# A four-stage layer on eight cores: feed-forward activations turned by DMA instead of by TensorE

**Profiler page.** One profiled execution on the slowest core, in us unless ns is written; L12 is line 12 of the kernel. 1 busy time (PEld: TensorE's weight loads), 2 busy tenths in 40 slices (PEclk: granted clock), 3 DMA queues, 4 the chain that ended last, 5 costly groups with the idle time before them and its releaser, 6 DMA issues.

```text
span 1819.3 us, 31367 instructions; the slowest of 8 cores (1808.0 to 1819.3 us)
## 1 busy us (share of the span) xinstructions
PE 1613.8 (89%) x11044; PEld 929.0 (51%) x11044; DVE 1189.7 (65%) x2119; ACT 1003.4 (55%) x1360; POOL 231.2 (13%) x244
## 2 busy tenths in 40 slices
PE   2497878756899999999997999999889999999998
PEld 2265555443444444454555666666534545444444
DVE  4276788767767676767643555554666677776773
ACT  4386777765445454545445666666445545454543
POOL 1000100000121111111100111111111111111110
PEclk9688998787999999999998999999899999999999
DMA  9997466745049001010112211211210101011000
GB/s 173 254 300 240 152 201 187 207 144 173 25 79 177 36 35 45 26 47 24 47 44 64 71 71 71 71 71 71 95 58 24 47 24 47 27 44 37 34 24 24
DMA packets 57992, 163.33 MB, mean 90 GB/s; under 512 B 5856, under 2 KB 6112, under 8 KB 57840
## 3 DMA queue, kind: packets, MB, share of 16 engines
q1 hardware_dynamic: 46064, 132.49, 22.2%
q0 software_dynamic: 11776, 28.84, 8.0%
HBM read 147.16 MB, written 31.46 MB: 98 GB/s over the span
## 4 chain that ended last, share of the span: by engine, by line
PE 70%; DVE 12%; DMA 7%; issue 5%; ACT 3%; SPq 1%; POOL 1%; DVEq 0%; ACTq 0%; POOLq 0%
PE pb L665 24%; PE pb L652 23%; PE pb L720 5%; DMA warena<-wr_t 3%; PE pbf L761 2%; DMA w<-w_t 2%; PE pbf L641 2%; DVE sa L1321 2%; PE pbf L779 2%; PE pb L761 2%; PE pb L641 1%; PE pb L779 1%; PE pb L512 1%; PE pb L554 1%; PE pb L745 1%
## 5 line engine op out<-in xcount | busy, mean ns | idle before, releaser
L652 PE MATMUL pb<-w,xqT 128*128 128x512 fp8e4 x2048 | 471.4, 381 | 7.3 <-DVE hbuf L1481 4.4
L665 PE MATMUL pb<-w,hqT 128*128 128x512 fp8e4 x2048 | 452.0, 379 | 0.0
L665 PEld LDWEIGHTS pb<-w,hqT 128*128 128x128 bf16 x2048 | 199.0, 98 | 234.4
L652 PEld LDWEIGHTS pb<-w,xqT 128*128 128x128 bf16 x2048 | 196.0, 98 | 223.5 <-issue 13.1
L1062 ACT ACTIVATE hbuf<-hbuf 128x1024 f32<-128x1024 f32 x128 | 134.6, 1051 | 144.6 <-DVE hbuf L1481 141.0
L1056 ACT ACTIVATE hqT<-pb,cst 128x1024 bf16<-128x1024 f16 x64 | 71.3, 1114 | 174.1 <-PE pb L641 174.1
L1067 ACT ACTIVATE sqjunk<-hbuf 128x1024 bf16<-128x1024 f32 x128 | 135.0, 1055 | 9.6 <-ACT hbuf L1062 1.1
L1481 DVE SCALAR_TENSOR_TENSOR hbuf<-pb,warena 128x512 f32<-128x512 f32 x128 | 93.9, 747 | 65.5 <-PE pb L652 62.6
L1481 DVE SCALAR_TENSOR_TENSOR hbuf<-pb,fx,b1r 128x512 f32<-128x512 f32 x128 | 93.9, 747 | 63.7 <-PE pb L652 61.1
L720 PE MATMUL pb<-xnT,warena 128*128 128x256 bf16 x1024 | 119.4, 276 | 4.2 <-ACT kT L1122 4.2
L720 PEld LDWEIGHTS pb<-xnT,warena 128*128 128x128 bf16 x1024 | 99.9, 99 | 17.3 <-issue 4.4
(11 more groups left out here) (245 smaller groups left out, 2502.4 us busy)
## 6 DMA issues: line engine op xcount, KB each, us to landing
w<-w_t SPq DMA_DIRECT2D x32, 1024.0 KB, 12.9
xt<-r_hbm SPq DMA_DIRECT2D x53, 512.0 KB, 4.0
w<-w_t SPq DMA_DIRECT2D x34, 512.0 KB, 7.7
r_hbm<-xt SPq DMA_DIRECT2D x25, 512.0 KB, 2.6
stage<-w_t SPq DMA_DIRECT2D x22, 512.0 KB, 6.8
y<-xt SPq DMA_DIRECT2D x16, 512.0 KB, 2.9
r_hbm<-xt POOLq DMA_DIRECT2D x8, 512.0 KB, 5.6
xt<-x POOLq DMA_DIRECT2D x8, 512.0 KB, 10.2
```

Of the source, the lines that this page charges most:

```text
L652: m = e.matmul(pb[cb % 4][:], xqT[:, 128 * ic:128 * ic + 128], W8[:, 4096 * cb + 512 * ic:4096 * cb + 512 * ic + 512], start=(ic == 0), st ...
L665: m = e.matmul(pb[4 + oh][:], hqT[:, 128 * hc:128 * hc + 128], W8[:, o:o + 512], start=(hc == 0), stop=(hc == 31))
```

**Starting point.**

| what | value |
|---|---|
| median of 3 runs | 1821.04 us (1817.19 to 1839.97) |
| the profiled execution: its own time | 1820.37 us |
| the profiled execution: its span | 1819.3 us |
| PE busy | 1613.8 us (89%) |
| DVE busy | 1189.7 us (65%) |
| ACT busy | 1003.4 us (55%) |
| POOL busy | 231.2 us (13%) |
| matmuls of the hidden blocks (L652), 2048 | 471.4 us busy |
| matmuls of the output blocks (L665), 2048 | 452.0 us busy |
| DMA, all queues | 163.33 MB, mean 90 GB/s |

**Task.**

```
x = x + attn_a(layernorm(x))       # gated linear recurrence
x = x + ffn(layernorm(x))          # feed-forward 0
x = x + attn_b(layernorm(x))       # kernelized linear attention, matrices Wq, Wk, Wv, Wo
x = x + ffn(layernorm(x))          # feed-forward 1, same weights

def bitlinear(x, w, b):            # w1: 4096 x 1024, w2: 1024 x 4096
    xn = rmsnorm(x)
    xq = round(xn * s), s = 127 / max|xn| per token        # whole numbers
    wq = round(w / mean|w|) in -1, 0, 1
    return (xq @ wq.T) * scales + b
def ffn(x): return bitlinear(gelu(bitlinear(x, w1, b1)), w2, b2)
```

**Patch.** The 16-bit whole numbers in `xq16` and `hq16` are no longer turned by TensorE. ScalarE takes the offset away and writes them back in place as bf16 (`x_whole`, and `h_whole` for each quarter of the hidden values). SyncE then issues a transposing DMA from SBUF to SBUF (`x_turn`, 128x1024; `h_turn`, one per quarter, 128x1024 each), and TensorE waits for the DMA's semaphore. `xqT` gets a second buffer; the identity and TensorE's transposes of these stages go. SyncE's program interleaves the turns with the loads and stores of the residual rows. GpSimd issues the second attention's matrices as 32 DMAs of 128 rows, three per tile from tile 2 on. The junk output of the squares becomes fp8.

```diff
+    hb, b2r, yb, xq16, hq16, hqT = g["hbuf"], g["b2r"], g["yb"], g["xq16"], g["hq16"], g["hqT"]
+    xqT = (g["xqT0"], g["xqT1"])
+    xqb, hqb = xq16[:].bitcast(BF16), hq16[:].bitcast(BF16)
-    pth = (pb[6][:].bitcast(F16), pbf[:].bitcast(F16))
...
             if gg == 8:
+                x_turn(e, 0)
 
+    def x_turn(e, n):
+        e.wait_ge(S["a_xc"], n + 1)
+        if n % 16 > 1:
+            e.wait_ge(S["p_m1"], 8 * n - 8)
+        e.dma_start_transpose(out=xqT[n % 2][:].rearrange("p (a t) -> p a t", t=128),
+                              in_=xqb).then_inc(S["d_xt"], 16)
+
+    def h_turn(e, n, j):
+        e.wait_ge(S["a_hc"], 4 * n + j + 1)
+        if j < 3 and n % 16:
+            e.wait_ge(S["p_hb"], 3 * n - 2 + j)
+        if j == 3 and n % 16:
+            e.wait_ge(S["p_m2"], n)
+        e.dma_start_transpose(out=hqT[:, 1024 * j:1024 * j + 1024].rearrange("p (a t) -> p a t", t=128),
+                              in_=hqb[:, 1024 * j:1024 * j + 1024]).then_inc(S["d_ht%d" % j], 16)
+
     def ffn_stream(e, f, src, dst):
-        for n in range(16):
-            k = 16 * f + n
-            if n >= 4:
+        for n in range(17):
+            if n:
+                for j in range(4):
+                    h_turn(e, 16 * f + n - 1, j)
+            if 2 <= n < 14:
+                k = 16 * f + n + 2
                 e.wait_ge(S["v_m2"], k - 3)
-                e.dma_start(out=dst[:, ffn_tile(k - 4), :], in_=xs(n)).then_inc(S["d_xs%d" % (n % 4)], 16)
-                e.wait_ge(S["d_xs%d" % (n % 4)], 16 * (k // 4 - f))
-                e.dma_start(out=xs(n), in_=src[:, ffn_tile(k), :]).then_inc(S["d_xl%d" % (n % 4)], 16)
+                e.dma_start(out=dst[:, ffn_tile(k - 4), :], in_=xs(k)).then_inc(S["d_xs%d" % (k % 4)], 16)
+                e.wait_ge(S["d_xs%d" % (k % 4)], 16 * (k // 4 - f))
+                e.dma_start(out=xs(k), in_=src[:, ffn_tile(k), :]).then_inc(S["d_xl%d" % (k % 4)], 16)
+            if n < 15:
+                x_turn(e, 16 * f + n + 1)
...
             add_bias(n)
-            if n == 2:
-                for wi, nm in enumerate(BW):
-                    e.dma_start(out=W[:, 8192 * wi:8192 * wi + 8192].rearrange("p (a o) -> p a o", o=C),
-                                in_=dr[nm].rearrange("(a p) o -> p a o", p=128)).then_inc(S["d_bw"], 16)
+            if 2 <= n < 13:
+                for i in range(3 * n - 6, min(3 * n - 3, 32)):
+                    e.dma_start(out=W[:, 1024 * i:1024 * i + 1024],
+                                in_=dr[BW[i // 8]][128 * (i % 8):128 * (i % 8) + 128, :]).then_inc(S["d_bw"], 16)
...
-
-    def q_transposes(e, n):
-        e.wait_ge(S["a_xq"], n + 1)
-        if n % 16 > 1:
-            e.wait_ge(S["a_ht"], 4 * (n - 2) + 3)
-        for i in range(8):
-            m = e.transpose(pth[0][:, 128 * i:128 * i + 128], xq16[:, 128 * i:128 * i + 128], ident16[:])
-        m.then_inc(S["p_xt"], 1)
...
-        def h_transposes(n, j):
-            e.wait_ge(S["v_hq"], 4 * n + j + 1)
-            if j == 0 and n % 16 < 15:
-                e.wait_ge(S["a_xt"], n + 2)
-            if j or n % 16:
-                e.wait_ge(S["a_ht"], 4 * n + j - 1)
-            for i in range(8):
-                o = 1024 * j + 128 * i
-                m = e.transpose(pth[j % 2][:, 128 * i:128 * i + 128], hq16[:, o:o + 128], ident16[:])
-            m.then_inc(S["p_ht"], 1)
...
-                m = e.matmul(pb[cb % 4][:], xqT[:, 128 * ic:128 * ic + 128],
+                m = e.matmul(pb[cb % 4][:], xqT[n % 2][:, 128 * ic:128 * ic + 128],
...
-            e.wait_ge(S["a_ht"], 4 * n + k + 1)
+            e.wait_ge(S["d_ht%d" % k], 16 * n + 16)
...
-            if k == 3:
-                m.then_inc(S["p_m2"], 1)
+            m.then_inc(S["p_m2" if k == 3 else "p_hb"], 1)
 
         for n in range(16 * f, 16 * f + 17):
-            first, last = n % 16 == 0 and n < 16 * f + 16, n == 16 * f + 16
+            first, last = n == 16 * f, n == 16 * f + 16
             if not last:
-                e.wait_ge(S["a_xt"], n + 1)
-            for cb in range(8):
-                places = (4, 5, 6, 7) if n % 16 == 1 else (1, 2, 4, 5)
-                if not first and cb in places:
-                    h_transposes(n - 1, places.index(cb))
-                if not last:
+                e.wait_ge(S["d_xt"], 16 * n + 16)
+                for cb in range(8):
                     hidden_block(n, cb)
-                if first and cb == 3:
-                    q_transposes(e, n + 1)
             if not first:
                 if (n - 1) % 16 > 0:
                     e.wait_ge(S["v_m2"], n - 1)
                 for k in range(3):
                     output_block(n - 1, k)
-            if not first and n < 16 * f + 15:
-                q_transposes(e, n + 1)
-            if last and f == 0:
-                e.wait_ge(S["a_ht"], 64)
-                b_transposes(e, 0)
-                b_transposes(e, 1)
-            if not first:
+                if last and f == 0:
+                    e.wait_ge(S["v_res"], 32)
+                    b_transposes(e, 0)
+                    b_transposes(e, 1)
                 output_block(n - 1, 3)
...
-        e.wait_ge(S["d_bw"], 64)
+        e.wait_ge(S["d_bw"], 512)
...
         fx, o = fxs[n // 16], 32 * (n % 2)
         e.wait_ge(S["v_al"], n + 1)
         if n % 16:
-            e.wait_ge(S["p_xt"], n)
+            e.wait_ge(S["d_xt"], 16 * n)
         e.activation(xq16[:], yb[:], Act.Identity, bias=cst[:, 0:1],
                      scale=fx[:, o + 20:o + 21]).then_inc(S["a_xq"], 1)
 
-    def xq_evac(e, n):
-        e.wait_ge(S["p_xt"], n + 1)
-        if n % 16:
-            e.wait_ge(S["p_m1"], 8 * n)
-        e.activation(xqT[:], pth[0], Act.Identity, bias=cst[:, 1:2], scale=1.0).then_inc(S["a_xt"], 1)
+    def x_whole(e, n):
+        e.wait_ge(S["a_xq"], n + 1)
+        e.activation(xqb, xq16[:], Act.Identity, bias=cst[:, 1:2], scale=1.0).then_inc(S["a_xc"], 1)
 
-        def h_evac(n, j):
-            e.wait_ge(S["p_ht"], 4 * n + j + 1)
-            if j == 0 and n % 16:
-                e.wait_ge(S["p_m2"], n)
-            e.activation(hqT[:, 1024 * j:1024 * j + 1024], pth[j % 2], Act.Identity, bias=cst[:, 1:2],
-                         scale=1.0).then_inc(S["a_ht"], 1)
+        def h_whole(n, j):
+            e.wait_ge(S["v_hq"], 4 * n + j + 1)
+            e.activation(hqb[:, 1024 * j:1024 * j + 1024], hq16[:, 1024 * j:1024 * j + 1024], Act.Identity,
+                         bias=cst[:, 1:2], scale=1.0).then_inc(S["a_hc"], 1)
...
             e.activation(g["sqjunk"][:], hb[:, 1024 * j:1024 * j + 1024], Act.Square,
-                         accum_out=fx[:, o:o + 1]).then_inc(S["a_hs"], 1)
-
+                         accum_out=fx[:, o:o + 1], saturate=False).then_inc(S["a_hs"], 1)
+
+        x_quant(e, 16 * f + 1)
+        x_whole(e, 16 * f + 1)
         for n in range(16 * f, 16 * f + 17):
-            first, last = n % 16 == 0 and n < 16 * f + 16, n == 16 * f + 16
-            if first:
+            if n > 16 * f:
+                for j in range(4):
+                    h_whole(n - 1, j)
+            if n < 16 * f + 16:
+                for j in range(4):
+                    gelu(n, j)
+                    square(n, j)
+            if 16 * f < n < 16 * f + 15:
                 x_quant(e, n + 1)
-            else:
-                h_evac(n - 1, 0)
-                h_evac(n - 1, 1)
-            if not last:
-                gelu(n, 0)
-                square(n, 0)
-            if not first:
-                h_evac(n - 1, 2)
-            if not last:
-                gelu(n, 1)
-            if not first:
-                h_evac(n - 1, 3)
-            if not last:
-                square(n, 1)
-                gelu(n, 2)
-                if first:
-                    xq_evac(e, n + 1)
-                square(n, 2)
-                gelu(n, 3)
-                square(n, 3)
-            if not first and n < 16 * f + 15:
-                x_quant(e, n + 1)
-                xq_evac(e, n + 1)
+                x_whole(e, n + 1)
...
-            if n % 16:
-                e.wait_ge(S["p_ht"], 4 * n)
             for j in range(4):
+                if n % 16:
+                    e.wait_ge(S["d_ht%d" % j], 16 * n)
                 e.tensor_scalar(out=hq16[:, 1024 * j:1024 * j + 1024], in0=hb[:, 1024 * j:1024 * j + 1024],
                                 scalar1=fx[:, o + 28:o + 29], scalar2=C16, op0=Alu.mult,
                                 op1=Alu.add).then_inc(S["v_hq"], 1)
```

More of the change, by code:

```diff
@@ L30, in host_constants @@
         "c_ident": np.eye(128).astype(bfdt),
-        "c_ident16": np.eye(128).astype(np.float16),
         "c_mask_ec": np.tril(np.ones((128, 128))).T.astype(bfdt),
@@ L99 @@
          ("obT", [128, C], BF16), ("rx", [128, C], F32)]
[L102 to L105, removed]
+SB_FF = [("yb", [128, C], F32), ("xq16", [128, C], F16), ("xqT0", [128, C], BF16), ("b2r", [128, C], F32),
```

(80 more changed lines are left out.)

**After the run.** The edit saved 3.1% of the run time.

The changed kernel takes 1766.94 us (median of 4 runs) where the kernel before takes 1819.89 us beside it: a ratio of 0.969 (95% interval 0.963 to 0.975), 3.1% faster. Timed a second time beside other runs of the kernel before it took 1761.93 us, a ratio of 0.9686 (0.9667 to 0.9705). In some executions the cores of a die show a lower granted clock (1812.93 us for the changed kernel, 1964 to 2008 us for the kernel before), and these are left out of the ratios.

What follows compares the result with a forecast made beforehand. TensorE bounds the feed-forward stages before the change, the input's transposing DMA after it: 32 x (29.9 - 28.7) = 38 us gained, about 3 us back, so 1821 - 35 = 1786 us, range 1748 to 1880 us.

Steps and rivals of the forecast that it cites:

- What TensorE gives up: In the feed-forward stages: 40 transposes per tile leave TensorE, 2.25 us of about 29.9 us; 32 tiles could give 72 us.
- The input's turn is the tight hand-off: In each feed-forward tile: the input's transposing DMA is issued at 24.0 us, TensorE wants it at 27.7, leaving 3.7 us.
- the hidden values' turns are not: In each feed-forward tile: their quarters are ready about when the next hidden blocks start, a good 13 us before needed.
- The turn's length: The input's transposing DMA in each feed-forward tile: 4.7 us, giving a period of 28.7 us and 38 us of gain.
- The edges: First and last tiles, where DMA latency lies open, and the attention matrices' pieces in feed-forward 0: about 3 us back.
- The slower side: In feed-forward tiles: a transposing DMA takes 9 us, a tile 33.0 us, the kernel 1920 us; over 2% slower: chance 0.32.

**Why the prediction was right in direction and too small in size.**

**The main cause.** The change makes the kernel 3.1% faster (1819.89 to 1766.94 us) because it takes 40 transposes per tile off TensorE, which bounds the feed-forward stages: a tile of 128 tokens went from 29.9 us to 27.8 us in the mean. It is shown by giving back only that: with as many transposes of an idle matrix on TensorE beside the DMA turns, in 28 of the 32 tiles, a tile took 29.86 us again, as before, and the kernel 1821.0 us, the time of before (ratio 1.0006, 0.9996 to 1.0016). Nothing of the gain per tile comes from the evacuations out of PSUM that went away; ScalarE does passes of the same number and length instead (1009.4 us busy against 1003.4).

**What TensorE gives up: right.** The prediction put 40 transposes at 2.25 us and a tile before at 29.9 us. The tile with idle transposes was 29.86 us, and TensorE's 128 matmuls alone take 27.63 us.

**The input's turn is the tight hand-off, the hidden values' turns are not: right.** With the input's turn done twice, the second issued 3.1 us after the first, TensorE waited 3.2 us in each of 29 tiles and the kernel took 1903.97 us, so that chain has no slack. The prediction had the chain end 1.0 us behind TensorE's own work; it ends level with it. For the hidden values' turns TensorE did not wait within the tiles: the first quarter's lands 11 us before its output block starts. With two of VectorE's maxima moved behind its evacuations, which gives the chain 2.4 us of slack, the last waits for the input's turn (2.2 to 4.2 us by core) went and a tile took 27.63 us; but the first tiles and the ends of the stages got as much longer, so the two stages together gained nothing by it.

**The turn's length: the term that was mis-sized.** The prediction estimated 4.7 us from issue to landing, more than a plain load of 4.0 us, and so a tile bounded by this chain at 28.7 us and 38 us of gain. A turn of 256 KB takes 3.0 us (hidden quarters 3.3 us). Two smaller misses went the other way: the turn was issued 24.6 us into the tile instead of 24.0, and the matmul starts 0.25 us after the landing, for which the prediction had no term. 24.6 + 3.0 + 0.25 = 27.8 us, level with TensorE's own 27.6. With only the turn's length right the prediction's chain would have ended at 27.0 us and looked free; it is the other two that make it level. The two stages gained 60 us in the 30 tiles between first and last output blocks. The Trainium skill, Advanced Engine Details and Errata, section X-Bar Transpose, says that such a DMA is as fast as a regular one; no run here times a plain transfer of the same size and route, and 3.0 us for 256 KB beside 3.0 us for a plain store and 4.4 us for a plain load of 512 KB fit it without showing it.

**The edges: right in sign and near in size, by luck, for the cause was another.** About 3 us were put down to turns whose latency lies open in first and last tiles and to the matrices' pieces. The first tiles gained 2.2 and 2.4 us, and the pieces cost the input's turns nothing (3.0 to 3.1 us): they are issued some 11 us before the turn and have landed when it starts. What took 7.4 us back was the end of feed-forward 0: SyncE's program has the stores of tiles 12 and 13 and the second attention's first loads behind the last hidden turns. Together that is 2.8 us back, the forecast 3 us from other terms. With these ahead of them the boundary is 5.7 us shorter, and the kernel takes 1757.0 us where the unaltered changed kernel, timed a second time, takes 1761.93 us.

**What was not seen.** The pieces were taken for a small cost. They keep some 22 of the 53 to 58 us of gain: with the second attention's matrices in four large loads again the kernel took 1786.29 us, 19 and 24 us more than in the changed kernel's two timings, since one input turn took 18.9 us and the hidden turns behind it up to 29.9 us.

**The slower side: did not come.** It needed a turn of 9 us in all tiles, and was priced at 1920 us. The input turned twice, 6.4 us from the first issue to the second landing, already took 1903.97 us: 137 us more than turned once, of which 93.5 us are waits and 45 us the lower clock after 21 of the 29 waits. The prediction priced the waits alone, so that side was probably priced too low.

**What to carry to other kernels.**

Where one engine has no gaps, work moved from it to an idle one counts in full, if the chain that feeds the busy engine keeps within its own time: add up that chain from the rows, up to the issue, then the new transfer, then the step from its landing to the first instruction that waits for it. Look next at the program order of the queue that gets the new transfers, at stage boundaries above all, for everything behind them now waits for what they wait for. And keep large transfers away from a short one with a deadline: cut them into pieces that have landed when the short one is issued. Slack won on one chain can be lost on another: moving the two maxima took away TensorE's waits for the input's turn, and the first tiles became up to 1.8 us longer.

**What the runs showed of the hardware.**

- A transposing DMA of 128x1024 two-byte elements from SBUF to SBUF takes SyncE 1.23 us to issue and lands 3.0 us after its issue (median; 3.9 us at times); four in a row are issued in 5.4 us. TensorE's first matmul follows the landing by 0.25 us. The 160 of them raise the DMA packets from 57992 to 227106, nearly all of the new ones under 512 B.
- Beside four loads that write 2 MB each, one landed after 18.9 us and the four behind it after up to 29.9 us, and issuing one of them took 12.7 us; plain transfers of 512 KB beside such loads took 7.6 and 8.1 us.
- A wait of 3.2 us of TensorE is followed by full clock in some tiles (granted 1.00, 64 matmuls in 14.0 us) and by a granted clock of 0.82 to 0.91 in others (15.3 to 16.9 us), so an added wait can cost nearly twice itself.
- Eight transposes of 128x128 in a row add 0.45 us to a stream of matmuls, 56 ns each. The Trainium skill, VectorE: DVE Perf Modes, section on the three transpose paths, gives 390 ns on TensorE and 1309 ns by DMA for one 128x128; no run here times one alone, but 8 of them, in a row on TensorE and in one DMA, took 0.45 us and 3.0 us, far below eight times those figures, and for such a series the measurement decides.
